# Ten 1024-column products and sums per sequence made on VectorE instead of GpSimd, the step's products moved to the next period, and new orders on every engine

**Profile.** One profiled execution on the slowest core, in us unless ns is written; L12 is line 12 of the kernel. 1 busy time (PEld: TensorE's weight loads), 2 busy tenths in 40 slices (PEclk: granted clock), 3 DMA queues, 4 the chain that ended last, 5 costly groups with the idle time before them and its releaser, 6 DMA issues.

```text
span 1138.9 us, 12545 instructions
## 1 busy us (share of the span) xinstructions
PE 657.3 (58%) x4290; PEld 486.8 (43%) x4298; DVE 802.8 (70%) x1194; ACT 656.3 (58%) x925; POOL 338.5 (30%) x239
## 2 busy tenths in 40 slices
PE   0322442417338975886788488848875992683800
PEld 0212431316237644753665267536744861452500
DVE  1836789868878796979688877987796785224055
ACT  7767754385337663774558465736673764453533
POOL 1200003102324171445135332723170344122311
PEclk9997776558758996897799678958995996795955
DMA  9502421001002000200020002001000100104025
GB/s 363 209 0 78 162 78 70 1 15 42 0 0 75 1 19 1 75 1 19 1 74 2 19 1 74 0 18 46 9 0 18 56 2 18 56 22 163 11 105 200
DMA packets 18398, 59.88 MB, mean 53 GB/s; under 512 B 1712, under 2 KB 1712, under 8 KB 15280
## 3 DMA queue, kind: packets, MB, share of 16 engines
q1 hardware_dynamic: 18352, 59.29, 14.0%
HBM read 46.70 MB, written 12.58 MB: 52 GB/s over the span
## 4 chain that ended last, share of the span: by engine, by line
DVE 30%; PE 27%; ACT 17%; issue 16%; POOL 8%; DMA 2%; SPq 0%; DVEq 0%; ACTq 0%; POOLq 0%
PE big L1368 8%; PE hid L1509 6%; DVE work L1028 5%; PE pair L1519 4%; DVE work L1090 3%; ACT work L593 3%; PE two L1419 2%; POOL work L472 2%; DVE work L1056 2%; PE two L1409 2%; POOL work L481 2%; DVE work L957 2%; DVE work L1062 2%; ACT work L662 1%; DVE sm L1036 1%
## 5 line engine op out<-in xcount | busy, mean ns | idle before, releaser
L1519 PE MATMUL pair<-w_late,work 128*128 128x512 f16 x512 | 128.5, 399 | 33.2 <-POOL work L481 33.2
L481 POOL TENSOR_TENSOR work<-work 128x512 f16<-128x512 f32 x64 | 83.3, 1305 | 199.9 <-ACT work L778 199.9
L1509 PE MATMUL hid<-work,w_late 128*128 128x256 f16 x1024 | 132.8, 287 | 13.5 <-DVE work L1176 7.2
L1368 PE MATMUL big<-work,w_x 128*128 128x256 bf16 x1024 | 125.7, 285 | 4.8 <-DVE work L1056 4.8
L1509 PEld LDWEIGHTS hid<-work,w_late 128*128 128x128 f16 x1024 | 104.2, 103 | 41.2 <-ACT work L768 9.0
L1368 PEld LDWEIGHTS big<-work,w_x 128*128 128x128 fp8e4 x1024 | 104.6, 102 | 21.5 <-issue 5.3
L1056 DVE TENSOR_TENSOR work<-big,work 128x512 f32<-128x512 f32 x96 | 64.0, 686 | 63.2 <-PE big L1368 62.8
L768 ACT ACTIVATE work<-hid,pk,sc 128x256 f32<-128x256 f32 x128 | 67.5, 557 | 67.3 <-PE hid L1509 57.5
L1028 DVE SCALAR_TENSOR_TENSOR work<-work,pk 128x256 f32<-128x256 f32 x128 | 98.7, 840 | 7.2 <-POOL work L459 7.2
L1519 PEld LDWEIGHTS pair<-w_late,work 128*128 128x128 f16 x512 | 50.8, 102 | 91.9 <-POOL work L481 38.8
L1090 DVE TENSOR_TENSOR_SCAN work<-work,cst 128x256 f32<-128x256 f32 x64 | 82.4, 1348 | 0.0
(11 more groups left out here) (182 smaller groups left out, 1555.2 us busy)
## 6 DMA issues: line engine op xcount, KB each, us to landing
work<-x SPq DMA_DIRECT2D x16, 512.0 KB, 5.6
work<-w SPq DMA_DIRECT2D x8, 1024.0 KB, 4.8
work<-wx SPq DMA_DIRECT2D x7, 1024.0 KB, 24.2
w_late<-wdt SPq DMA_DIRECT2D x4, 1024.0 KB, 13.9
work<-ctxt SPq DMA_DIRECT2D x8, 512.0 KB, 4.0
x_dram<-work SPq DMA_DIRECT2D x8, 512.0 KB, 3.0
y_dram<-work SPq DMA_DIRECT2D x16, 256.0 KB, 2.0
work<-x_dram SPq DMA_DIRECT2D x8, 512.0 KB, 5.9
```

The lines of the kernel that those rows point to most:

```text
L481: g.tensor_tensor(hl[:, o], h[:, o], hh[:, o], ALU.subtract).then_inc(hl_done.sem, 1)
L1368: last = t.matmul(big[use % NB][:, j], w[:, k, n0 + j * P:n0 + (j + 1) * P], rhs[:, k], start=(k == 0), stop=(k == kn - 1))
L1509: last = t.matmul(hid[i][:], w1v[:, k, m * P:(m + 1) * P], part_[:, k], start=(k == 0 and n == 0), stop=(k == KD - 1 and n == 1))
L1519: last = t.matmul(pair[i][:], part_[:, o, i * P:(i + 1) * P], w2v[:, m], start=(m == 0 and n == 0), stop=(m == KH - 1 and n == 1))
```

**Old kernel.**

- time, median of 3 runs: 1141.3 us (1140.06 to 1144.08)
- the profiled execution: time, span: 1140.81 us, 1138.9 us
- VectorE (DVE) busy: 802.8 us (70%)
- TensorE (PE) busy: 657.3 us (58%)
- ScalarE (ACT) busy: 656.3 us (58%)
- GpSimd (POOL) busy: 338.5 us (30%)
- chain that ended last: DVE 30%, PE 27%, ACT 17%, issue 16%, POOL 8%

**Computes.**

```python
# part 1: a gated recurrence in 1024 channels; every bitlinear has ternary weights and 8-bit rounding per token
xp  = bitlinear(rmsnorm(x), input_proj_w)
xc  = depthwise_conv1d(xp, conv_w, conv_b)                  # 4 taps
dt  = clip(softplus(bitlinear(xc, dt_proj_w)), 0.001, 1.0)  # "the step"
b_t, c_t = clip(split(bitlinear(xc, x_proj_w)), -5, 5)
alpha  = exp(clip(dt * A, -10, 0))
prefix = cumprod(alpha, axis=1)
y   = silu(prefix * cumsum(dt * b_t / prefix_shift) * tanh(c_t))
x   = layernorm(x + (x + bitlinear(y, out_proj_w)))
# part 2: _wkv, a decaying weighted average over the tokens, keys from x and values from ctx_2048
x   = layernorm(x + wkv(k=x, v=ctx_2048))
# part 3: feed-forward, 512 -> 2048 -> 512, ternary weights, gelu
f   = gelu(x @ W1q.T + b1) @ W2q.T + b2
x   = layernorm(x + fp4_activation(f))                      # one scale for the whole tensor
```

**Patch.** The product `u * z`, the two products of `state`, the sum in `conv`, the product of `values` and that of `average` (with its small copy) go from GpSimd to VectorE. Per sequence these are 10 operations on 1024 columns. GpSimd keeps the scaling of `x`, the differences in `hidden_low` and the small powers. In `conv`, tap 3 is now added onto `z` instead of `xc`, so that the sum of `xc` and `z` comes last. The products for `dt` (`DT_OUT`) stood at the end of a period on TensorE and VectorE and now stand at the beginning of the next. The orders in the bodies change on ScalarE, VectorE and TensorE, and the prologues likewise.

```diff
-            def conv(b, half):
-                c = slice(4 * half, 4 * half + 4)
-                wait(pool, tap0_done, b, 4 * half + 4)
-                wait(pool, tapm_done, b, 4 * half + 4)
-                g.tensor_tensor(xc[:, c], xc[:, c], z[:, c], ALU.add).then_inc(tap1_done.sem, 1)
-            def dt_b(b, half):
-                s = slice(4 * half, 4 * half + 4)
-                wait(pool, dt_done, b, half + 1)
-                wait(pool, bc_done, b, half + 1)
-                g.tensor_tensor(u[:, s], u[:, s], z[:, s], ALU.mult).then_inc(u_done.sem, 1)
-            def state(b, half):
-                s = slice(4 * half, 4 * half + 4)
-                wait(pool, pm_done, b, half + 1)
-                g.tensor_tensor(u[:, s], u[:, s], al[:, s], ALU.mult).then_inc(hs_done.sem, 1)
-                wait(pool, hs_done, b, half + 1)
-                wait(pool, tc_done, b, half + 1)
-                g.tensor_tensor(cy[:, s], cy[:, s], u[:, s], ALU.mult).then_inc(yy_done.sem, 1)
...
-            def values(b):
-                wait(pool, ek_done, b)
-                wait(pool, v_in, b)
-                wait(pool, t2_done, b - 1)
-                g.tensor_tensor(ekv, ek, v, ALU.mult).then_inc(ekv_done.sem, 1)
-            def average(b):
-                wait(pool, rd_done, b)
-                wait(pool, num_done, b)
-                g.tensor_tensor(ekv, ekv, ek, ALU.mult).then_inc(q_done.sem, 1)
-                wait_apart(pool, pool_held, q_done, b)
-                g.tensor_copy(ekv[:, :, 0:1], v[:, :, 0:1]).then_inc(y0_done.sem, 1)
...
             def body(b):
-                at(average, b - 1)
+                at(x_scaled, b + 2)
                 at(mixed_rsqrt, b - 1)
-                at(x_scaled, b + 2)
-                at(dt_b, b + 1, 0)
-                at(dt_b, b + 1, 1)
                 at(hidden_low, b - 1, 0)
                 at(hidden_low, b - 1, 1)
                 at(hidden_low, b - 1, 2)
                 at(hidden_low, b - 1, 3)
-                at(conv, b + 2, 0)
-                at(state, b + 1, 0)
-                at(conv, b + 2, 1)
                 at(hidden_low, b - 1, 4)
                 at(hidden_low, b - 1, 5)
                 at(hidden_low, b - 1, 6)
-                at(state, b + 1, 1)
                 at(hidden_low, b - 1, 7)
                 at(mixer_rsqrt, b)
-                at(values, b)
...
             def body(b):
+                at(x_squares, b + 2)
                 at(softplus_exp, b + 1, 0)
-                at(x_squares, b + 2)
                 at(softplus_exp, b + 1, 1)
                 at(softplus_log, b + 1, 0)
                 at(softplus_log, b + 1, 1)
+                at(y_rounded, b, 0)
                 at(alpha, b + 1, 0)
                 at(alpha, b + 1, 1)
-                at(y_rounded, b, 0)
                 at(x2_high, b - 1)
+                at(y_rounded, b, 1)
                 at(gelu, b - 1, 0)
-                at(y_rounded, b, 1)
+                at(y_channels, b, 0)
                 at(gelu, b - 1, 1)
-                at(y_channels, b, 0)
-                at(gelu, b - 1, 2)
                 at(y_channels, b, 1)
                 at(sum_abs, b + 1, 0)
                 at(x_transposed, b + 2)
+                at(gelu, b - 1, 2)
+                at(sum_abs, b + 1, 1)
+                at(tanh, b + 1)
                 at(gelu, b - 1, 3)
-                at(sum_abs, b + 1, 1)
                 at(conv_tap, b + 2, 0)
-                at(tanh, b + 1)
                 at(conv_tap, b + 2, 1)
                 at(gelu, b - 1, 4)
...
             def conv(b, half):
-                for k in range(2, TAPS):
-                    for j in range(4):
-                        m = 4 * half + j
-                        if k == 2:
-                            wait(dve, tap1_done, b, half + 1)
-                        else:
-                            wait(dve, taps_done, b, 8 * half + 4 * (k - 3) + j + 1)
-                        t.scalar_tensor_tensor(xc[:, m], xp[:, m, k:k + T], pcol("cw", TAPS * m + k), xc[:, m],
-                                               ALU.mult, ALU.add).then_inc(taps_done.sem, 1)
+                c = slice(4 * half, 4 * half + 4)
+                for m in range(4 * half, 4 * half + 4):
+                    wait(dve, tap0_done, b, m + 1)
+                    t.scalar_tensor_tensor(xc[:, m], xp[:, m, 2:2 + T], pcol("cw", TAPS * m + 2), xc[:, m],
+                                           ALU.mult, ALU.add).then_inc(taps_done.sem, 1)
+                for m in range(4 * half, 4 * half + 4):
+                    wait(dve, tapm_done, b, m + 1)
+                    t.scalar_tensor_tensor(z[:, m], xp[:, m, 3:3 + T], pcol("cw", TAPS * m + 3), z[:, m],
+                                           ALU.mult, ALU.add).then_inc(taps_done.sem, 1)
+                wait(dve, taps_done, b, 8 * half + 8)
+                t.tensor_tensor(xc[:, c], xc[:, c], z[:, c], ALU.add).then_inc(tap1_done.sem, 1)
...
+            def dt_b(b, half):
+                s = slice(4 * half, 4 * half + 4)
+                wait(dve, dt_done, b, half + 1)
+                wait(dve, bc_done, b, half + 1)
+                t.tensor_tensor(u[:, s], u[:, s], z[:, s], ALU.mult).then_inc(u_done.sem, 1)
+            def state(b, half):
+                s = slice(4 * half, 4 * half + 4)
+                wait(dve, pm_done, b, half + 1)
+                t.tensor_tensor(u[:, s], u[:, s], al[:, s], ALU.mult).then_inc(hs_done.sem, 1)
+                wait(dve, hs_done, b, half + 1)
+                wait(dve, tc_done, b, half + 1)
+                t.tensor_tensor(cy[:, s], cy[:, s], u[:, s], ALU.mult).then_inc(yy_done.sem, 1)
+            def values(b):
+                wait(dve, ek_done, b)
+                wait(dve, v_in, b)
+                wait(dve, t2_done, b - 1)
+                t.tensor_tensor(ekv, ek, v, ALU.mult).then_inc(ekv_done.sem, 1)
+            def average(b):
+                wait(dve, rd_done, b)
+                wait(dve, num_done, b)
+                t.tensor_tensor(ekv, ekv, ek, ALU.mult).then_inc(q_done.sem, 1)
+                wait(dve, q_done, b)
+                t.tensor_copy(ekv[:, :, 0:1], v[:, :, 0:1]).then_inc(y0_done.sem, 1)
...
             def body(b):
+                at(x_maximum, b + 2)
+                at(product_out, b + 1, DT_OUT, 0)
                 at(mixed, b - 1)
+                at(product_out, b + 1, DT_OUT, 1)
+                at(mixed_norm, b - 1)
+                at(y_scales, b, 0)
                 at(product_out, b + 1, B_OUT, 0)
-                at(y_scales, b, 0)
-                at(mixed_norm, b - 1)
-                at(x_maximum, b + 2)
-                at(product_out, b + 1, B_OUT, 1)
                 at(x2_low, b - 1)
                 at(y_scales, b, 1)
+                at(product_out, b + 1, B_OUT, 1)
                 at(x_quantised, b + 2)
                 at(decay, b + 1, 0)
+                at(dt_b, b + 1, 0)
+                at(recurrence, b + 1, 0)
+                at(product_out, b + 1, C_OUT, 0)
                 at(decay, b + 1, 1)
-                at(product_out, b + 1, C_OUT, 0)
-                at(recurrence, b + 1, 0)
+                at(dt_b, b + 1, 1)
+                at(recurrence, b + 1, 1)
                 at(product_out, b + 1, C_OUT, 1)
-                at(recurrence, b + 1, 1)
                 at(largest, b + 1, 0)
                 at(prefix, b + 1, 0)
                 at(finite, b + 1, 0)
+                at(state, b + 1, 0)
                 at(projected, b + 2)
                 at(largest, b + 1, 1)
                 at(prefix, b + 1, 1)
                 at(finite, b + 1, 1)
+                at(state, b + 1, 1)
                 at(mixer_out, b)
                 at(conv, b + 2, 0)
                 at(mixer_norm, b)
+                at(conv, b + 2, 1)
                 at(ffn_out, b - 1)
-                at(conv, b + 2, 1)
                 at(conv_scales, b + 2, 0)
+                at(values, b)
                 at(conv_scales, b + 2, 1)
                 at(wkv, b)
-                at(product_out, b + 2, DT_OUT, 0)
-                at(product_out, b + 2, DT_OUT, 1)
+                at(average, b)
...
-                        wait(pe, taps_done, b, 2 * k + 8)
+                        wait(pe, tap1_done, b, k // 4 + 1)
...
             def body(b):
+                at(products, b + 1, DT_OUT, 0)
                 at(average_back, b - 1)
+                at(products, b + 1, DT_OUT, 1)
+                at(y_tokens, b, 0)
                 at(products, b + 1, B_OUT, 0)
-                at(y_tokens, b, 0)
-                at(products, b + 1, B_OUT, 1)
                 at(x2_transposed, b - 1)
                 at(y_tokens, b, 1)
+                at(products, b + 1, B_OUT, 1)
                 at(ffn, b - 1, 0)
+                at(y_channels, b, 0)
                 at(products, b + 1, C_OUT, 0)
-                at(y_channels, b, 0)
                 at(ffn, b - 1, 1)
+                at(y_channels, b, 1)
                 at(products, b + 1, C_OUT, 1)
```

(72 more changed lines are left out.)

**Forecast.** The prediction took VectorE's chain of waits from scans to last tap as the bound: 45 to 40 us, 5 us per period, 35 us over seven, with prologue even and step's products zero, giving 1108 us, between 1080 and 1145.

**Effect.** Slower: a run takes 1.5% more time than it did.

The changed kernel takes 1159.01 us (median of 4 runs, 1156.51 to 1159.55) against 1141.3 us before: ratio 1.0147, 95% interval 1.0124 to 1.0171. It is slower by some 18 us. The profiled execution has a span of 1157.7 us.

The account below looks back on a forecast made before the run.

Parts of the forecast that it names:

- the sum's silence on the new orders of TensorE and ScalarE: Whole period: the forecast sum, 5 us per period and 35 us over seven, has no term for TensorE's and ScalarE's changed orders.
- VectorE is slow while GpSimd works, so its busy time stays about even with the added work: VectorE per period: 12.2 us added, against 7.25 us removed in scans, 4.3 in taps, 5 to 8 in smaller slowdowns.
- The stretch from the recurrence's scans to the convolution's last tap shrinks from 45 to 40 us, 5 us per period, 35 us in all: VectorE's chain, about 601 to 646 us: products of 2.4 to 2.7 us on GpSimd plus hand-overs take 1.2 us.
- The step's products only move across the period's boundary, zero: Chain at the period's end: products for the step, 9.10 us, move to the next period's head and count as zero.
- The strongest way to the other side: ScalarE's order: softplus and alpha delay the feed-forward 5 us per period, exposing VectorE's added work; about 1155 us; slower overall 0.20.

**Why the prediction was wrong.**

**The main cause.** The measured loss comes from the new orders, not from the moved work: with the ten operations alone moved and the old orders kept, the kernel took 1113.6 us, and the whole change took 1159.0. Over five periods in the middle of the run VectorE is busy for 419.8 us in the one and 419.7 in the other, so what the orders cost there is waiting. TensorE now makes the input projection of the next sequence ahead of the fourth of the feed-forward part's eight steps (`ffn, 3`) and stands 7.7 us on VectorE, which empties the projection's buffers late; the feed-forward part ends late, and GpSimd's in-order queue, where the inverse square root for the mixer's norm stands behind the last of the feed-forward's differences, hands this on to VectorE as a wait of 9.7 us per period. With nothing but the projection put back behind that step the changed kernel took 1132.2 us instead of 1159.0; with nothing but that root moved forward in GpSimd's queue, 1130.8; with both, 1129.6. These two lines thus carry 29 of the 45 us. Which of the other order changes cost the 16 us that are left stays open; in the five periods that part is slower work of VectorE (433.5 us busy with both lines mended) and not waiting.

**The step that failed** is the sum's silence on the new orders of TensorE and ScalarE. The sum priced what was moved between engines and the products of the step, and took the remaining lines of the orders as worth nothing, without a reason. One pair of swapped lines on TensorE was worth 27 us, as much as the whole gain of the moved work.

**VectorE is slow while GpSimd works, so its busy time stays about even with the added work: right.** It measured 802.8 us before and 793.7 after, though VectorE does 80 more operations of 1024 columns. The Trainium skill, "SBUF — State Buffer", section "Who interferes with whom", says that a VectorE instruction with two inputs in SBUF contends with a GpSimd instruction that reads SBUF. The traces agree: four prefix scans, which read two inputs in SBUF, take 9.66 us beside a busy GpSimd and 2.41 without it. The Trainium skill, "GPSIMD Engine Reference", section "Key points", puts VectorE at about twice GpSimd's speed for elementwise work. The traces agree: 1.22 us against 2.36 to 2.60 for 1024 columns.

**The stretch from the recurrence's scans to the convolution's last tap shrinks from 45 to 40 us, 5 us per period, 35 us in all: right for the stretch, 8 us too large in the sum.** With the ten operations alone on VectorE and the old orders kept, that stretch takes 40.2 us where it took 44.7. But the period falls only from 107.4 to 103.9 us, and the kernel takes 1113.6 us, 27 us less than before; 5 us of these came ahead of the periods, where the prediction expected nothing. (35 us from 1141.3 give 1106, not quite the 1108 that were written.) The prediction of 1108 us was close to the time of that kernel, not of the whole change.

**The step's products only move across the period's boundary, zero: not contradicted, and tested only where it could hardly show.** Put back to the period's end, the changed kernel took 1159.65 us, as without that; but it still waited 9.8 us per period at the mixer's norm, which can hide a gain ahead of it.

**The strongest way to the other side: a real cost, but not the one that decided.** It named softplus and alpha, which come later and stand ahead of the feed-forward part's input, so that this part starts 5 us later in each period, and gave about 1155 us. VectorE's wait for that input is there, 6.2 us, but with the input put ahead of alpha only 10 us of 1159 came back. Measured from the adding of the average in both kernels, VectorE's part of that input starts only 1.7 us later than before (15.4 us against 13.7), while the feed-forward's fifth step starts 10.4 us later. That 1155 lies near the measured 1159 is luck.

**What to carry to other kernels.**

Price every changed line of an in-order engine's order, also where no work is added: ask for each step what it waits for, and what stands behind it meanwhile. A step that needs a buffer emptied by the busiest engine should not stand ahead of a long chain that doesn't need it, and a small operation that the critical engine waits for should not stand in the queue of a chain that may run late. When a wait is mended, look at the busy time as well: here part of the saved wait came back as slower work beside another engine. Change the engine of the work and the order of the work in separate steps, since here one gave 27 us and the other took 45.

**What the runs showed of the hardware.**

The slowing of VectorE by GpSimd is very uneven. Beside three 1024-column and two 512-column operations of GpSimd, one after another, four prefix scans grew from 2.41 to 9.66 us, while GpSimd's own 1024-column operation grew only from about 2.35 to 2.74 us. With most of that work off GpSimd, its remaining 512-column differences and the scaling of `x` still stretch four taps from 1.66 to 4.67 us where they meet, so the gain depends on what is placed beside them: with the ten operations alone moved the 64 instructions of tap 3 took 26.6 us, and with both order lines mended, where GpSimd's work falls beside them, 50.6.
